# A transformer block on eight cores: the next head's query projection moves from behind the attention loop to its front, with the weighted sums dealt out between its tiles

**Profiler page.** One profiled execution on the slowest core, in us unless ns is written; L12 is line 12 of the kernel. 1 busy time (PEld: TensorE's weight loads), 2 busy tenths in 40 slices (PEclk: granted clock), 3 DMA queues, 4 the chain that ended last, 5 costly groups with the idle time before them and its releaser, 6 DMA issues.

```text
span 5357.2 us, 43732 instructions; the slowest of 8 cores (5334.9 to 5357.2 us)
## 1 busy us (share of the span) xinstructions
PE 4264.2 (80%) x18032; PEld 1819.9 (34%) x18032; DVE 1008.4 (19%) x1324; ACT 824.3 (15%) x659; POOL 224.6 (4%) x432
## 2 busy tenths in 40 slices
PE   0375666566665666657999999999999999999999
PEld 0121222222222222223444444444444444444444
DVE  3352222222222222221111001110011100011100
ACT  4102222222222222221010000100000100001000
POOL 0000000000000000000000000000000000000000
PEclk9987777777777777778999999999999999999999
DMA  9500000000000000005443554444553345543354
GB/s 163 135 1 11 8 8 8 8 9 8 8 8 9 8 8 8 4 5 184 157 156 135 184 186 188 157 157 157 182 211 146 153 149 183 182 177 149 119 188 148
DMA packets 139171, 545.03 MB, mean 102 GB/s; under 512 B 43824, under 2 KB 68416, under 8 KB 95584
## 3 DMA queue, kind: packets, MB, share of 16 engines
q0 software_dynamic: 60720, 465.67, 24.9%
q1 hardware_dynamic: 78256, 76.56, 5.3%
HBM read 345.06 MB, written 33.55 MB: 71 GB/s over the span
## 4 chain that ended last, share of the span: by engine, by line
PE 78%; DVE 8%; ACT 8%; DMA 3%; issue 2%; DVEq 0%; ACTq 0%; POOL 0%; SPq 0%; POOLq 0%
PE ps_sc L624 17%; PE ps_av L670 17%; PE ps_sc L641 17%; ACT expT L504 7%; PE ps_av L361 5%; PE ps_sm L374 5%; PE ps_sc L493 4%; PE ps_sm L680 4%; PE ps_sm L405 3%; PE ps_av L405 3%; DMA x_t<-x_nat 2%; PE ps_sc L488 1%; DVE tmp L261 1%; DVE tmp L266 1%; DVE tmp L264 1%
## 5 line engine op out<-in xcount | busy, mean ns | idle before, releaser
L624 PE MATMUL ps_sc<-xn_t,wg_sb 128*128 128x512 bf16 x4096 | 928.3, 380 | 27.4 <-DMA xn_t<-xn_scr 27.4
L641 PE MATMUL ps_sc<-xn_t,wu_sb 128*128 128x512 bf16 x4096 | 925.8, 379 | 0.0
L670 PE MATMUL ps_av<-fuse,wd_sb 128*128 128x512 bf16 x4096 | 894.5, 379 | 4.6 <-DVE fuse L650 4.6
L504 ACT ACTIVATE expT<-ps_sc,bias_h,isq_sb 128x2048 bf16<-128x2048 f32 x256 | 526.6, 2057 | 880.6 <-PE ps_sc L488 880.5
L624 PEld LDWEIGHTS ps_sc<-xn_t,wg_sb 128*128 128x128 bf16 x4096 | 401.3, 98 | 512.8 <-issue 31.2
L670 PEld LDWEIGHTS ps_av<-fuse,wd_sb 128*128 128x128 bf16 x4096 | 400.5, 98 | 488.8 <-issue 6.5
L641 PEld LDWEIGHTS ps_sc<-xn_t,wu_sb 128*128 128x128 bf16 x4096 | 400.8, 98 | 483.3
L632 ACT ACTIVATE gate_sb<-ps_sc,sg_sb 128x512 bf16<-128x512 f32 x256 | 175.9, 687 | 2417.6 <-PE ps_sc L624 2417.6
L650 DVE SCALAR_TENSOR_TENSOR fuse<-ps_sc,su_sb,gate_sb 128x512 bf16<-128x512 f32 x256 | 192.2, 751 | 1600.2 <-PE ps_sc L641 1600.2
L493 PE MATMUL ps_sc<-qr,kr 128*128 128x512 bf16 x768 | 249.5, 441 | 298.0 <-ACT expT L504 298.0
L361 PE MATMUL ps_av<-expT,vtm 128*128 128x512 bf16 x960 | 317.8, 461 | 113.0 <-ACT expT L504 113.0
(11 more groups left out here) (86 smaller groups left out, 1437.9 us busy)
## 6 DMA issues: line engine op xcount, KB each, us to landing
wg_sb<-wg POOLq DMA_DIRECT2D x128, 1024.0 KB, 4.7
wu_sb<-wu POOLq DMA_DIRECT2D x128, 1024.0 KB, 6.6
wd_sb<-wd POOLq DMA_DIRECT2D x64, 2048.0 KB, 8.7
wo_sb<-wo POOLq DMA_DIRECT2D x64, 512.0 KB, 8.1
x_t<-x_nat POOLq DMA_DIRECT2D x16, 1024.0 KB, 8.9
xT_sb<-xT SPq DMA_DIRECT2D x64, 256.0 KB, 7.3
outT<-out_sb SPq DMA_DIRECT2D x64, 256.0 KB, 7.1
wq_sb<-wq POOLq DMA_DIRECT2D x16, 512.0 KB, 5.0
```

The lines of the kernel that those rows point to most:

```text
L504: s.activation(expT[p][:, b0:b0 + 4, :], ps_sc[:, :, :], AF.Exp, bias=bias_h[:, p2:p2 + 1], scale=isq_sb[:]), chain=False)
L624: t_.matmul(PS(b), wg_sb[p][:, d, j:j + 128], xn_t[tp][:, d, :], start=(d == 0), stop=(d == DC - 1)))
L641: t_.matmul(PS(b), wu_sb[p][:, d, j:j + 128], xn_t[tp][:, d, :], start=(d == 0), stop=(d == DC - 1)))
L670: t_.matmul(PS(b), wd_sb[p][:, i, :], fuse[:, i, :], start=(i == 0), stop=(i == IC - 1)))
```

**Old kernel.**

| what | value |
|---|---|
| time, two runs | 5357.57 and 6096.87 us (median 5727.22) |
| the profiled execution's own time | 5358.7 us |
| its span, slowest core (cores 5334.9 to 5357.2) | 5357.2 us |
| TensorE matmul busy | 4264.2 us, 80% |
| VectorE, ScalarE busy | 1008.4 us (19%), 824.3 us (15%) |
| attention heads (402 to 2485 us): span, TensorE busy | 2083 us, 1252.80 us |
| granted TensorE clock there, and after 2500 us | 0.73 and 1.00 |

**Reference program.**

```python
def attn(x, W_q, W_k, W_v, W_o):          # 16 heads, 4 key/value heads
    Q, K, V = x @ W_q, x @ W_k, x @ W_v   # split into heads of 128
    Qr, Kr = rope(Q), rope(K)
    scores = einsum('bhqd,bhkd->bhqk', Qr, Kr) / 128 ** 0.5
    weights = softmax(scores, axis=-1)
    out = einsum('bhqk,bhkd->bhqd', weights, V)
    return out.reshape(b, s, d) @ W_o

def ffn(x, ...):                          # 2048 -> 8192 -> 2048, int8 weights
    fuse = silu(qmatmul(x, w_gate, s_gate)) * qmatmul(x, w_up, s_up)
    return qmatmul(fuse, w_down, s_down)

xn = layernorm(x)
out = x + attn(xn) + ffn(x)
```

**Change tried.**

`prepare_head` is dissolved. The query projection of a head now stands at the front of that head's own loop. Its four tiles go to the four banks of `ps_sc` (0 to 3), and the norm goes through the common helper `norm_max` in bank 6. Between the tiles stand the value and sum matmuls of the last step of the head before, one batch (8 matmuls) behind each tile, with that step's reciprocal and store behind the fourth tile. In the steps, the batches of `emit_avsums_batch` are dealt out one ahead of each of the four score batches, where before two stood ahead of each of the first two, and the reciprocal stands at the end of the step. Step 0 of a head has none of them. `qr` and `bias_h` have one buffer in place of two.

```diff
         sd_sb = sb_("sd_sb", [128, DC], F32)
         stats = sb_("stats", [128, 2, 8], F32)
         smal = sb_("smal", [1, 32], F32)
-        bias_h = sb_("bias_h", [128, 2], F32)
+        bias_h = sb_("bias_h", [128, 1], F32)
         rb_sb = sb_("rb_sb", [128, 512], F32)
         eps_sb = sb_("eps_sb", [128, 1], F32)
@@ -251,7 +251,7 @@
             tmp0 = sba("tmp0", [64, 512], F32)
             tmp1 = sba("tmp1", [64, 512], F32)
             expT = [sba("expT%d" % i, [128, DC, 512], BF16) for i in range(2)]
-            qr = [sba("qr%d" % i, [128, S], BF16) for i in range(2)]
+            qr = sba("qr", [128, S], BF16)
             sqt = [sba("sqt%d" % i, [128, 512], BF16) for i in range(2)]
             attn_o = [sba("attn_o%d" % i, [128, 512], BF16) for i in range(2)]
 
...
-            def prepare_head(hh):
-                par = hh % 2
-                ew("t", L["wq%d" % par], wq_val[hh])
-                mm_banks = [4, 6, 4, 6]
+            exp_last_of = {}
+            pend_head = [None, None]
+            for h in range(H):
+                gk = h // 4
+                if h + 1 < H:
+                    if h >= 1:
+                        ew("g", st_, qproj_done[h - 1])
+                    wq_val[h + 1] = dma(
+                        "g", "wq%d" % ((h + 1) % 2), lambda g, i=h + 1,
+                        p=(h + 1) % 2: g.dma_start(wq_sb[p][:], wqd[i]))
+                ew("t", L["wq%d" % (h % 2)], wq_val[h])
                 qrope = [0] * NT
                 for t in range(NT):
-                    b = mm_banks[t]
-                    te_claim(b)
-                    qp = mm_group(DC, lambda t_, d, tt=t, b2=b, p=par:
-                                  t_.matmul(PS(b2), wq_sb[p][:, d, :],
+                    te_claim(t)
+                    qp = mm_group(DC, lambda t_, d, tt=t, hh=h:
+                                  t_.matmul(ps_sc[:, tt, :],
+                                            wq_sb[hh % 2][:, d, :],
                                             xn[:, d, tt * TS:tt * TS + TS],
                                             start=(d == 0), stop=(d == DC - 1)))
-                    qproj_done[hh] = qp
-                    npar = norm_max.par
-                    norm_max.par ^= 1
-                    ew("s", st_, qp)
-                    if norm_max.free[npar]:
-                        ew("s", st_, norm_max.free[npar])
-                    sqd = es(lambda s, p2=npar, b2=b: s.activation(
-                        sqt[p2][:], PS(b2), AF.Square), chain=False)
+                    qproj_done[h] = qp
+                    sqd = norm_max(ps_sc[:, t, :], 16, t == 0, qp)
                     ew("v", st_, qp)
                     ew("v", ss, sqd)
-                    qrope[t] = rope(PS(b), qr[par][0:64, t * TS:t * TS + TS],
-                                    qr[par][64:128, t * TS:t * TS + TS], t * TS)
-                    psum_free[b] = (sv, qrope[t])
-                    ob = 10 - b
-                    te_claim(ob)
-                    ew("t", ss, sqd)
-                    nm = mm_group(1, lambda t_, i, p2=npar, b2=ob: t_.matmul(
-                        PS(b2)[0:1, :], ones_bf[:, 0:1], sqt[p2][:],
-                        start=True, stop=True))
-                    norm_max.free[npar] = nm
-                    ew("v", st_, nm)
-                    sl = 16 + par
-                    if t == 0:
-                        rmx = ev(lambda v, s2=sl, b2=ob: v.reduce_max(
-                            smal[0:1, s2:s2 + 1], PS(b2)[0:1, :], axis=AX.X))
-                    else:
-                        ev(lambda v, b2=ob: v.reduce_max(
-                            smal[0:1, 26:27], PS(b2)[0:1, :], axis=AX.X))
-                        rmx = ev(lambda v, s2=sl: v.tensor_max(
-                            smal[0:1, s2:s2 + 1], smal[0:1, s2:s2 + 1],
-                            smal[0:1, 26:27]))
-                    psum_free[ob] = (sv, rmx)
-                gk2 = hh // 4
-                ev(lambda v, gg=gk2, s2=16 + par: v.tensor_add(
-                    smal[0:1, 24:25], smal[0:1, s2:s2 + 1],
-                    smal[0:1, gg:gg + 1]))
+                    qrope[t] = rope(ps_sc[:, t, :],
+                                    qr[0:64, t * TS:t * TS + TS],
+                                    qr[64:128, t * TS:t * TS + TS], t * TS)
+                    psum_free[t] = (sv, qrope[t])
+                    if pend is not None:
+                        emit_avsums_batch(pend, t)
+                        if t == NT - 1:
+                            emit_attn_epilogue(pend, pend_head[0],
+                                               pend_head[1])
+                            pend = None
+                ev(lambda v, gg=gk: v.tensor_add(
+                    smal[0:1, 24:25], smal[0:1, 16:17], smal[0:1, gg:gg + 1]))
                 negc = ev(lambda v: v.tensor_scalar_mul(
                     smal[0:1, 25:26], smal[0:1, 24:25], NEG_CBOUND))
                 te_claim(6)
@@ -448,34 +430,18 @@
                 bmm = mm_group(1, lambda t_, i: t_.matmul(
                     ps_sm[0][:, 0:1], ones1f[:], smal[0:1, 25:26],
                     start=True, stop=True))
-                if last_exp_par[par]:
-                    ew("v", ss, last_exp_par[par])
+                if exp_last:
+                    ew("v", ss, exp_last)
                 ew("v", st_, bmm)
-                bd = ev(lambda v, p=par: v.tensor_copy(
-                    bias_h[:, p:p + 1], ps_sm[0][:, 0:1]))
-                psum_free[6] = (sv, bd)
-                qrope_of[hh] = qrope
-                bias_of[hh] = bd
-
-            prepare_head(0)
-            for h in range(H):
-                gk = h // 4
-                par = h % 2
-                if h + 1 < H:
-                    if h >= 1:
-                        ew("g", st_, qproj_done[h - 1])
-                    wq_val[h + 1] = dma(
-                        "g", "wq%d" % ((h + 1) % 2), lambda g, i=h + 1,
-                        p=(h + 1) % 2: g.dma_start(wq_sb[p][:], wqd[i]))
-                qrope = qrope_of[h]
-                bias_done = bias_of[h]
+                bias_done = ev(lambda v: v.tensor_copy(
+                    bias_h[:], ps_sm[0][:, 0:1]))
+                psum_free[6] = (sv, bias_done)
                 for q in range(NT):
                     qp = q % 2
                     exp_b = [0] * 4
                     for b in range(4):
-                        if pend is not None and b < 2:
-                            emit_avsums_batch(pend, 2 * b)
-                            emit_avsums_batch(pend, 2 * b + 1)
+                        if pend is not None:
+                            emit_avsums_batch(pend, b)
                         if b == 0:
                             ew("t", sv, qrope[q])
                         for j in range(4):
@@ -484,15 +450,15 @@
                             kc = 4 * b + j
                             last = j == 3
                             em("t", lambda t_, jj=j, k=kc, gg=gk, a=q * TS,
-                               p=par, la=last:
+                               la=last:
                                (t_.matmul(ps_sc[:, jj, :],
                                           kr[:, gg, k * 128:k * 128 + 128],
-                                          qr[p][:, a:a + TS], start=True,
+                                          qr[:, a:a + TS], start=True,
                                           stop=True, skip_group_check=True)
                                 .then_inc(st_.h, 1)) if la else
                                t_.matmul(ps_sc[:, jj, :],
                                          kr[:, gg, k * 128:k * 128 + 128],
-                                         qr[p][:, a:a + TS], start=True,
+                                         qr[:, a:a + TS], start=True,
                                          stop=True, skip_group_check=True))
                         sc_done = st_.inc(1)
                         if q == 0 and b == 0:
@@ -500,26 +466,17 @@
                         if b == 0 and expT_free[qp]:
                             ew("s", st_, expT_free[qp])
                         ew("s", st_, sc_done)
-                        exp_b[b] = es(lambda s, p=qp, b0=4 * b, p2=par:
-                                      s.activation(
-                                          expT[p][:, b0:b0 + 4, :],
-                                          ps_sc[:, :, :], AF.Exp,
-                                          bias=bias_h[:, p2:p2 + 1],
-                                          scale=isq_sb[:]), chain=False)
+                        exp_b[b] = es(lambda s, p=qp, b0=4 * b: s.activation(
+                            expT[p][:, b0:b0 + 4, :], ps_sc[:, :, :], AF.Exp,
+                            bias=bias_h[:], scale=isq_sb[:]), chain=False)
                         for j in range(4):
                             psum_free[j] = (ss, exp_b[b])
-                        if b == 1 and pend is not None:
```

(10 more changed lines are left out.)

**After the run.** Change in run time: -8.2%.

| | before | after |
|---|---|---|
| time, all runs | 5353.66 to 6096.87 us (10) | 4917.88 to 5625.36 us (11) |
| ratio of the undisturbed runs | 1 | 0.9177, 95% interval 0.9145 to 0.9209 |
| profiled execution, span of its slowest core | 5357.2 us | 4925.3 us |
| TensorE matmul busy, for the same 18032 matmuls | 4264.2 us | 4113.9 us |
| mean granted TensorE clock, that core | 0.894 | 0.940 |

In some executions of every kernel here a die is held at a lower granted clock, so the ratios compare undisturbed runs only, and the rows shown are of cores that were not held down (the wait of 47.0 us told further down is of one that was).

A forecast was written before the change was run, and what follows sets the result against it. Where the change acts, TensorE's waits and the clock that falls in them were taken to bound the kernel. 26 + 9 + 17 + 49 = 101 us a head, 28 us less, 450 us over 16 heads: 4905 us, range 4790 to 5070.

The forecast's parts named there:

- The projections' waits: Preparation: each projection's 5.47 us wait vanishes with a bank per tile; four tiles take 26 us in place of 50.57.
- The tail: End of the preparation: rotation, reciprocal and bias now stand in series, about 9 us bare; the wait before was 6.32 us.
- Steps 1 to 3: A head's later steps: 15.2 us each in place of 20.37 at full clock; 49 us together with 3 us extra.
- the surcharge of 3 us: Extra time charged to a head's step 1 alone, for regaining the full clock: 3 us.
- Step 0: First step of a head, now only scores: 4.2 us a batch at the half clock, 17 us in place of 20.78.
- The sum: One attention head: 26 + 9 + 17 + 49 = 101 us, 28 us less; 16 heads give 450 us.
- The way to the other side: Rival: clock at half level throughout, a head takes 141 us, the kernel 5540 us; chance of slower 0.05.

**Why the prediction was right.**

The main cause: in attention TensorE no longer waits for banks that are blocked, and the work that now stands in its short waits keeps its clock up for most of a step. With the preparation's four projection tiles in four banks of their own, the maximum of the norm taken ahead of the rotation, and nothing else changed, the kernel took 0.9491 of the time before (5072.77 us in the profiled execution). With the value and sum batches dealt out one ahead of each score batch and nothing else changed, it took 0.963 of it. Both together, with the last step's matmuls left where they were, took 0.9008; the whole change 0.9177 (0.9145 to 0.9209).

- **The projections' waits, said to vanish with a bank for each tile: right.** Before, three of a head's four projections claimed the bank of the tile before's norm, whose maximum VectorE took only after the rotation: 243.9 us of waits in all. After, they are gone. I had forecast 26 us for four tiles plus 9 us of tail, 35 us; the preparation takes 35.00 us. With that alone changed, banks and order, it takes 30.32 us in place of 50.57 us. Which of the two is needed was not tested. I had not named the wait that comes in their place: the first projection now waits for the last exponential, 34.5 us in the kernel.
- **The tail, said to grow to about 9 us by rotation, reciprocal and bias in series: right in size, and only in part for that reason.** The wait for the bias went from 6.32 to 8.92 us, and over the kernel from 96.4 to 143.3 us. But with no reciprocal in it and no value or sum matmuls between the tiles it is 9.26 us. There TensorE starts a tile every 4.8 us while VectorE takes about 5.8 us for one, and the tail waits for what VectorE is behind. In the changed kernel a tile takes TensorE 6.5 us, VectorE keeps up, and the reciprocal and product take the place of that delay.
- **Steps 1 to 3, forecast at 49 us together: slightly too low.** They take 16.91 + 16.71 + 16.82 = 50.4 us. I had priced a step at 15.2 us at the full clock (my own terms, four times 3.3 us and 1.8 us, give 15.0), and a step whose clock stays up does take 15.02 us; but only 5 of 48 are of that kind. I charged the loss of clock to step 1 alone, with 3 us for which no row of before stands. In fact each step starts with a wait of 2.30 us for the last exponential of the step before, and in most the clock falls to its half level (1.2 GHz) behind it, until the scores of the first batch. That costs about 1.7 us in each of the three steps, and step 1 only 0.2 us more than step 2. So the surcharge of 3 us stood in the wrong place and still made up for 3 of some 5 us lost, which is luck.
- **Step 0, forecast at 17 us at the half clock: right.** It takes 17.16 us at a granted clock of 0.50.
- **The sum, 101 us a head: right in kind, 2 us short.** A head takes 102.96 us and 26.58 us less than before; I had 28 us and 450 us in all, and the trace is 431.9 us shorter. The 4905 us forecast stand against 4917.88 to 4925.52 us in the undisturbed runs.
- **The way to the other side, the clock at its half level throughout and 5540 us: did not come.** The clock rose instead, from 0.73 in the attention part before to 0.83 after.

How much of it is clock? With sixteen matmuls of no use put into the last two waits of each step of the old kernel, and nothing taken away, a step in which the clock stayed at its full level took 17.74 us in place of 20.37 us, and the kernel 0.9767 (0.9725 to 0.9809) of its time. The change brings steps 1 and 2 to about 16.8 us. So of the 3.6 us that such a step gained, 2.6 us can be had by the clock alone. That I priced the step from its rows at the full clock was therefore the step that carried the prediction. The Trainium skill (TensorE: Matmul & The Clock Gate, A second HAM failure mode: psum-queue depth-cycling) says that cycling through PSUM banks can leave TensorE idle between groups of matmuls so often that its clock swings between its two levels. The trace before agrees: behind two waits of 2.30 us three score matmuls took 1.44 us in place of 0.81 us.

Over the whole trace matmul busy time fell by 4264.2 - 4113.9 = 150.3 us for the same matmuls, and the time outside it by 431.9 - 150.3 = 281.6 us. The ends of matmuls are modelled, so this split is rough.

What I did not see is that a part of the change costs time. I took it as given that the last step's 32 value and sum matmuls are well placed between the projection tiles. With them left in step 0 the preparation takes 28.41 us in place of 35.00 us, step 0 takes 17.33 us in place of 17.16 us, and the kernel 4811.33 to 4824.05 us in place of 4917.88 to 4925.52 us. The traces show two parts of what the preparation loses. The matmuls delay the projections, so that VectorE starts the last tile's rotation 25.5 us after the first projection and not 23.1 us after it (1106.55 - 1081.01 and 1145.51 - 1122.38). Then the reciprocal (3.36 us) and the product (0.69 us) stand in front of the bias that TensorE waits for; this is the larger part. The matmuls between the tiles with the reciprocal behind the bias were not tried. Step 0 gains nothing by losing its matmuls: with them its waits for the exponentials are 0.57 us at the full clock, and without them 2.30 us at the half level.

The two parts alone give 3.7% and 5.1%, which is less than the 9.9% of both together by about 60 us. TensorE's waits account for most of that. With only the batches dealt out, the reciprocal, moved to the end of the step, keeps bank 4 taken, and the first projection tile waits for it and its product, 47.0 us in all on one core. With only the preparation changed, the first tile waits 34.5 us for the last exponential. Before, it waited for neither, and with both parts together only the 34.5 us stand. That the wait of 47.0 us makes the difference was not tested by itself, and the rest is open.

**What to carry to other kernels.**

When two stages share banks, look at what VectorE does between the read that frees a bank and the work before it: a bank of its own for each tile, with the read that frees the norm's bank taken first, took 20 us off a 50 us preparation. Deal independent matmuls out over all short waits rather than in lumps ahead of some; here most waits of 2.3 us left in a step cost their own length and then a slower clock behind them. Before work is moved to another stage, check that the stage it leaves gets shorter: step 0 did not. Check too what else comes along with it: here it was a reciprocal, in front of a result that TensorE waits for.

**What the runs showed of the hardware.**

- Work added to waits made the kernel faster: with 16 extra matmuls a step, of which none is used, a step whose granted clock rose from 0.75 to 1.00 took 2.63 us less, and the kernel took 0.9767 of its time.
- The granted clock fell with no wait in a step longer than 2.30 us: with such waits ahead of each of the last two score batches it was full at the first of them and down at the second. In the changed kernel a single wait of 2.30 us at a step's start, after three of 0.57 us, is followed by the half level in most steps (four sum matmuls in 1.91 us from 1048.78 us). In 5 of 48 steps it is not, and these take 15.02 us at a granted clock of 1.00. With the extra matmuls in the old kernel, whose steps have that wait of 2.30 us and two of 0.57 us, the clock stayed at 1.00 for two whole steps and was 0.90 in the third.
